# All weighted sums of four heads issued as one burst behind the last shifted product, in place of two bursts

### What does this kernel compute?

```python
xn = layernorm(x)                                   # (4, 512, 512)
xh = heads(xn)                                      # (B, H, S, 32)
c = layernorm(einsum('bhsd,hld->bhsl', xh, Wdkv)) * ln_g + ln_b
q_lat = einsum('bhsd,hdl->bhsl', xh, einsum('hij,hlj->hil', Wq, Wuk))
scores = einsum('bhsl,bhtl->bhst', q_lat, c) / sqrt(128)
w = softmax(where(causal, scores, -inf))            # (B, H, 512, 512)
v = einsum('bhsl,hld->bhsd', c, Wuv)
oh = einsum('bhsd,hed->bhse', einsum('bhst,bhtd->bhsd', w, v), Wo_h)
x = x + layernorm(merge(oh) @ Wo.T + bo)
h = layernorm(x)
f = silu((h @ w_gate) * s_gate) * ((h @ w_up) * s_up)
x = x + layernorm((f @ w_down) * s_down)            # weights int8, inner width 2048
```

### What does the change do?

The weighted sums of key tile t = 0 move from slot 11n + 25 to slot 11n + 31, ahead of those of t = 1, 3 and 2. Their operands, their number and the slot in which the banks are emptied stay. The diff also deletes a class and a function that nothing in the kernel calls.

```diff
@@ -57,38 +57,6 @@
-class Step:
...
@@ -104,26 +72,6 @@
-def pipelined(eng, n, unit, stages, peel=4):
...
@@ -136,7 +84,7 @@
 A_COUNT = len(A_UNITS)
 B_COUNT = 10
-B_AT, C_AT, EVAC_AT = 17, ((0, 25), (1, 31), (3, 31), (2, 31)), 33
+B_AT, C_AT, EVAC_AT = 17, ((0, 31), (1, 31), (3, 31), (2, 31)), 33
```

### What did one profiled run look like?

One profiled execution on the slowest core, in us unless ns is written; L12 is line 12 of the kernel. 1 busy time (PEld: TensorE's weight loads), 2 busy tenths in 40 slices (PEclk: granted clock), 3 DMA queues, 4 the chain that ended last, 5 costly groups with the idle time before them and its releaser, 6 DMA issues.

```text
span 746.3 us, 12065 instructions
## 1 busy us (share of the span) xinstructions
PE 671.1 (90%) x3900; PEld 331.1 (44%) x3900; DVE 360.3 (48%) x749; ACT 302.7 (41%) x478; POOL 321.6 (43%) x436
## 2 busy tenths in 40 slices
PE   5686688888899999869799999999999999999995
PEld 4554344444444444333344444444444444444442
DVE  3634596777657787737354564322223221332222
ACT  1334346656655565635443444033311432133311
POOL 3079775766664444514334444123312333223321
PEclk9778899999999999979899999999999999999998
DMA  7122634333233222650003200010001000000001
GB/s 155 51 71 71 170 101 115 87 88 99 87 87 87 73 72 72 226 130 30 14 29 86 70 15 0 15 42 0 0 1 42 14 0 0 28 28 0 0 0 56
DMA packets 55529, 43.16 MB, mean 58 GB/s; under 512 B 31105, under 2 KB 45505, under 8 KB 55489
## 3 DMA queue, kind: packets, MB, share of 16 engines
q1 hardware_dynamic: 52352, 36.35, 17.5%
q0 software_dynamic: 3136, 6.29, 2.8%
HBM read 26.77 MB, written 12.71 MB: 53 GB/s over the span
## 4 chain that ended last, share of the span: by engine, by line
PE 78%; ACT 5%; issue 5%; DVE 4%; DMA 4%; POOL 2%; SPq 1%; ACTq 0%; POOLq 0%; DVEq 0%
PE PS L1304 30%; PE PS L1328 15%; PE PS L1272 10%; PE PS L1284 7%; PE PS L1176 4%; PE PS L1229 3%; DMA STK<-NMD 2%; ACT REG_P L719 1%; PE PS L1246 1%; PE PS L1197 1%; PE PS L1255 1%; DVE rowmax L941 1%; PE PS L1295 1%; PE PS L1231 1%; DVE REG_W L914 1%
## 5 line engine op out<-in xcount | busy, mean ns | idle before, releaser
L1304 PE MATMUL PS<-OT,REG_W 128*128 (+1 forms) x1024 | 223.6, 379 | 0.0
L719 ACT ACTIVATE REG_P<-PS,kscale 128x512 f32<-128x512 f32 x160 | 106.4, 689 | 119.8 <-PE PS L1250 72.2
L1304 PEld LDWEIGHTS PS<-OT,REG_W 128*128 (+1 forms) x1024 | 99.8, 98 | 121.6 <-issue 3.8
L941 DVE TENSOR_REDUCE rowmax<-PS 128x1 f32<-128x512 f32 (+3 forms) x176 | 109.0, 629 | 69.1 <-PE PS L1231 68.9
L608 POOL TENSOR_TENSOR REG_P<-STK,REG_P 128x512 f32 (+1 forms) x64 | 74.1, 1157 | 110.9 <-ACT REG_P L750 109.9
L1045 DVE SCALAR_TENSOR_TENSOR STK<-PS,sup,STK 128x512 f32<-128x512 f32 x64 | 48.0, 750 | 140.3 <-PE PS L1304 134.7
L565 POOL TENSOR_SCALAR_AFFINE_SELECT REG_P<-REG_P 128x256 f32<-128x256 f32 (+1 forms) x160 | 57.3, 361 | 117.7 <-ACT REG_P L719 117.7
L750 ACT ACTIVATE REG_P<-STK 128x512 f32 (+1 forms) x64 | 40.1, 627 | 92.7 <-DVE STK L1045 92.7
L1229 PE MATMUL PS<-STK 96*128 96x512 f16 (+3 forms) x256 | 65.5, 308 | 6.6 <-DVE rowmax L941 3.4
L1284 PE MATMUL PS<-WoT,OT 128*128 128x512 f32 x128 | 58.1, 596 | 0.0
L1328 PE MATMUL PS<-STK,REG_P 128*128 128x512 f16 x256 | 57.9, 379 | 0.0
(11 more groups left out here) (152 smaller groups left out, 845.3 us busy)
## 6 DMA issues: line engine op xcount, KB each, us to landing
REG_W<-in_L_attn_x SPq DMA_DIRECT2D x32, 256.0 KB, 3.1
STK<-SX SPq DMA_DIRECT2D x48, 128.0 KB, 3.0
STK<-SK SPq DMA_DIRECT2D x48, 128.0 KB, 3.4
SX<-REG_W SPq DMA_DIRECT2D x16, 256.0 KB, 3.4
SK<-REG_W SPq DMA_DIRECT2D x16, 256.0 KB, 2.0
out_x<-WoT SPq DMA_DIRECT2D x16, 256.0 KB, 2.0
REG_W<-in_L_ffn_w_gate POOLq DMA_DIRECT2D x1, 2048.0 KB, 8.1
REG_W<-in_L_ffn_w_up POOLq DMA_DIRECT2D x1, 2048.0 KB, 14.0
```

What stands on the lines that cost most here:

```text
L719: act.activation(prob[:, n % 2, k, :], bank(2 + v % 2), ACT.Exp, scale=kscale[:, 2:3])\
L941: dve.tensor_reduce(rowmax[:, n % 2, heads[0]:heads[-1] + 1, s], PS[:, u % 2, 0:len(heads) * w].rearrange("p (i c) -> p i c", c=w), AX.X, ...
L1304: last = pe.matmul(bank(2 * m + u).rearrange("p (s t) -> p s t", t=P), w_gu[:, m, k, bass.ds(i * P, P)], x2T[:, bass.ds(c * GROUPS + k, 1) ...
```

### How fast was the old version?

| | before |
|---|---|
| median of 3 runs | 745.98 us (745.61 to 746.51) |
| profiled execution | 748.2 us, span 746.3 us |
| PE busy | 671.1 us (90%) |
| DVE busy | 360.3 us (48%) |
| ACT busy | 302.7 us (41%) |
| POOL busy | 321.6 us (43%) |
| PE share of the chain that ended last | 78% |
| weighted sums (L1272), values / ones | 49.4 / 47.9 us, x512 each |
| granted TensorE clock, mean | 0.965 |

### Faster or slower?

The edit cost 3.3% of the run time.

The change made the kernel slower: 769.87 us (median of 5 runs, 768.61 to 773.58) against 745.98 us (745.45 to 747.58), a ratio of 1.0326 (95% interval 1.0302 to 1.035). The loss is 23.9 us where 7 us were predicted.

The account below looks back on a forecast made before the run. TensorE was taken to set the pace in the quads, but not alone: ScalarE and VectorE hold a stretch. Losses of 6 + 1.85 us, less about one for slack, gave 7 us: 753 us, range 746.5 to 758.5 us.

Parts of the forecast that it names:

- Direction and mechanism: Stretch k = 8 to next quad's k = 3: moving 1.85 us out lengthens the period; slower by over 0.2%, chance 0.77.
- k = 3 was forecast 0.8 us sooner: Quads with mixing work: VectorE idles only 0.83 us in the stretch, so product k = 3 comes about 0.8 us sooner.
- 1.0 us of loss per period: Quads with mixing work: k = 3 about 0.8 us sooner, burst 1.85 us longer, so 1.0 us lost per period.
- likeliest nothing: The eight or so earlier quads, with projection work in place of mixing: 0 to 0.5 us lost each, likeliest none.
- The reason given for VectorE: Mixing quads: score units wait for VectorE's maxima, ScalarE's normalisation for its statistics, exponentials releasing k = 3 queue behind; 0.83 us idle.
- Mixing quads: About six quads with mixing work in the slots, losing 1.0 us per period: 6 us in all.
- The quad that waits for its maxima to come back from DRAM: One quad waits 7.4 us; the moved t = 0 sums no longer overlap that wait, costing up to 1.85 us.
- The last three quads: At the tail, where exponentials alone hold TensorE, the loss was counted as zero.
- The forecast for the other side: Longer TensorE burst lets VectorE and ScalarE catch up, k = 3 1.85 us sooner: 744.5 us; faster by over 0.2%, chance 0.10.

### Why was the prediction wrong?

**Direction and mechanism held.** Each quad (a group of four heads) has a stretch in which TensorE waits for other engines, from shifted product k = 8 to product k = 3 of the next quad. The prediction said that taking the 1.85 us of weighted sums of key tile t = 0 out of it would not make it 1.85 us shorter, because other engines hold it, while the burst behind k = 3 grows by the full 1.85 us. That is the main cause. With the sums of t = 0 issued in both places, 29.6 us of products more than in the changed kernel, the kernel took 776.0 us against 769.9; against the changed kernel with its clock kept up (763.1 us, with products put into TensorE's idle time) that is 13.0 us. So the emptied stretches had freed 13.0 us of 29.6. In the quads with mixing work, where k = 3 was forecast 0.8 us sooner, the stretch freed 0.80 us (a period of 17.58 against 18.38 us), and 1.0 us of loss per period was forecast and 0.91 us measured, 17.58 against 16.67 us.

**The step that failed: "likeliest nothing" in the eight quads with projection work.** They were allowed 0 to 0.5 us each, and lost 16.9 us in the profiled execution, of 25.4 us in all 16 quads. By medians it is less, about half: with the change made in the last eight quads alone the kernel took 757.5 us, 12.2 us more than the kernel before beside it, so the first eight cost about 12 of the 23.9 us. The allowance was made without following the stretch: before the change TensorE already waited 1.1 us there for ScalarE's raw values, so ScalarE already set the pace at that point. After it TensorE waits 1.6 us for them and 0.5 to 0.6 us more for an exponential. With ScalarE's 0.62 us split of the input moved behind the raw values the periods fell from 17.73 to 17.22 us, which shows whose queue it is. Without any fall of the clock a period there lost 1.1 us, about as much as one with mixing work.

**The term that was missing: TensorE's clock.** The prediction priced the work at one clock, though the granted clock of the kernel before was 0.83 to 0.90 in the first 100 us, where TensorE stood idle for 31 us. After the change it fell to 0.83 to 0.92 in six of seven stretches of 20 us between 100 and 240 us, where it had been 1.00, and a product of 512 columns took 0.63 us in place of 0.38 us in the falls. With six useless products (1.46 us) put into the idle time of each of seven of those quads the clock stayed at 1.00 and the kernel took 763.1 us, 6.8 us less. So of the 23.9 us lost some 17 remain with the clock kept in those quads, and 6 to 7 are the clock. The long burst is not to blame: with the stretch filled again and the burst as long, the clock was 1.00. The Trainium skill, "TensorE: Matmul & The Clock Gate", section "A second HAM failure mode: psum-queue depth-cycling", describes a kernel in which small idle times between groups of products make the clock swing between its two levels and cost throughput; the traces here agree, with waits of 0.5 to 0.6 and 1.0 to 1.6 us ahead of the falls.

**The reason given for VectorE was only half right.** The prediction named its maxima and, through the statistics, ScalarE's normalisation. Cutting the statistics from 0.69 to 0.23 us took only 0.17 us off the period. The chain runs through VectorE's maxima and its sum that empties the output projection's PSUM bank, because the keys are written to the same bank; that link was overlooked, so that the loss came out nearly as forecast is in part luck. That this sum holds the keys is read from the chain and was not tried by itself.

**Smaller terms.** Mixing quads were counted as about six, 6 us in all; the steady period of 17.58 us against 16.67 stood in four of them, 3.6 us. The quad that waits for its maxima to come back from DRAM lost 1.4 us, forecast up to 1.85. The last three quads, set at zero because exponentials alone hold TensorE there, lost 3.4 us. The granted clock was lower there too (0.90 and 0.76 in 360 to 380 and 380 to 400 us, before 0.84 and 1.00); what part of the 3.4 us that is stays open. The forecast for the other side, in which the longer burst lets the others catch up, did not happen: VectorE's timeline shows it idle for only 0.21 us in the stretch. Each has two PSUM banks to work ahead into; that this is the limit was not tried.

### What carries over to other kernels?

Work of the busiest engine that stands between two waits for other engines can be nearly free (here 29.6 us of it cost 6.1 us on balance): before moving it, count how much sooner each engine of the stretch could really deliver, and price the whole move where it goes, in every kind of stretch and not only in the one that was looked at. A short burst in the middle of a chain of waits also kept TensorE's clock here; where such a filler has to go, look at the granted clock of the stretch, and at what fills the gap. Two products that share a PSUM bank tie engines together that the data do not.

### What did the runs show of the hardware?

Between 100 and 240 us of the changed kernel TensorE's clock fell to its lower level six times although no single wait there was longer than 1.64 us. The falls were not in each period: with the same waits of 0.60 and 1.60 us one quad kept its full clock and took 17.73 us, while the other four of quads 1 to 5 took 18.6 to 20.1 us. In a quad with mixing work waits of 0.33, 0.29 and 0.96 us in the same stretch left the clock at 1.00 (240 to 300 us). And 1.46 us of added products in each of seven quads, whose results are thrown away, made the kernel 6.8 us faster.
